# Three partial sums instead of two inside the scatter stage of a graph attention layer

**Profile.** How to read it: one execution, slowest core, us unless ns; L and a number is a source line. 1 busy time by engine, 2 the same in 40 slices (tenths; PEclk the granted TensorE clock), 3 DMA queues, 4 the chain that set the end, 5 groups by cost and what they waited for, 6 DMA issues and landing times. The chain is left out here.

```text
span 5422.2 us, 143976 instructions
## 1 busy us (share of the span) xinstructions
PE 4535.1 (84%) x35480; PEld 3646.7 (67%) x35865; DVE 4146.0 (76%) x11136; ACT 2744.1 (51%) x6463; POOL 3206.7 (59%) x3406
## 2 busy tenths in 40 slices
PE   8655566888888887899999899999898699889988
PEld 3544455666666666677777777777777477788887
DVE  7655555777777776778778788878877588899998
ACT  5333333444444444555555555555555243677776
POOL 3677777777777777777777777777777200000000
PEclk9888888999999999999999999999999899999999
DMA  6788866888888876777877877877877588999998
GB/s 208 183 252 251 252 194 215 267 264 262 266 261 262 252 209 201 226 238 237 244 235 239 246 237 238 243 235 239 245 237 232 161 219 219 258 259 258 265 265 230
DMA packets 1964810, 1288.09 MB, mean 238 GB/s; under 512 B 638970, under 2 KB 1857185, under 8 KB 1964700
## 3 DMA queue, kind: packets, MB, share of 16 engines
q1 hardware_dynamic: 1780245, 838.11, 59.6%
q0 software_dynamic: 154752, 435.99, 21.5%
q10 hardware_dynamic: 29704, 12.84, 0.9%
HBM read 716.22 MB, written 570.23 MB: 237 GB/s over the span
## 5 line engine op out<-in xcount | busy, mean ns | idle before, releaser
L1218 POOL DMA_INDIRECT slots<-rows,slot_i x3224 | 3114.7, 966 | 996.1 <-issue 909.3
L1277 PE MATMUL ps_row<-win,mixed 128*128 128x256 f32 x5840 | 1535.1, 409 | 283.4 <-ACT rows L1357 271.3
L1277 PEld LDWEIGHTS ps_row<-win,mixed 128*128 128x128 f32 x5840 | 1106.8, 202 | 487.5 <-ACT rows L1357 338.4
L1357 ACT ACTIVATE rows<-ps_row 128x512 f32<-128x512 f32 x1460 | 884.0, 606 | 110.2 <-PE ps_row L1277 109.7
L1354 ACT ACTIVATE rows<-lo_all 128x8 f32 (+1 forms) x403 | 87.3, 217 | 1535.5 <-DMA slots<-rows,slot_i 1535.5
L819 ACT ACTIVATE low<-ps_z 128x512 f32<-128x512 f32 x882 | 534.2, 606 | 542.9 <-PE ps_z L751 315.9
L1248 PE MATMUL ps_e<-ident,edges 128*128 128x128 f32 x3224 | 515.7, 285 | 292.1 <-ACT mixed L1346 197.1
L1248 PEld LDWEIGHTS ps_e<-ident,edges 128*128 128x128 f32 x3224 | 417.9, 147 | 460.7 <-ACT mixed L1346 208.1
L847 DVE TENSOR_TENSOR mid<-low,ps_z 128x512 f32<-128x512 f32 x882 | 602.8, 683 | 141.7 <-ACT low L819 114.0
L751 PE MATMUL ps_z<-onehot,q_bits 128*128 128x512 bf16 x2261 | 638.6, 382 | 22.1 <-DVE onehot L838 1.8
L838 DVE TENSOR_SCALAR onehot<-ps_ls,part 128x512 bf16<-128x512 bf16 x654 | 315.0, 482 | 360.0 <-ACT raised L792 181.7
(11 more groups left out here) (209 smaller groups left out, 6472.8 us busy)
## 6 DMA issues: line engine op xcount, KB each, us to landing
u_rows<-slots SPq DMA_DIRECT2D x1176, 258.0 KB, 3.4
edges<-edge_attr_dram SPq DMA_DIRECT2D x403, 256.0 KB
v_own<-slots SPq DMA_DIRECT2D x392, 258.0 KB, 3.9
q_bits<-qb_tab SPq DMA_DIRECT2D x882, 96.0 KB, 3.2
slots<-no_row SPq DMA_DIRECT2D x98, 528.0 KB
slots<-rows,slot_i POOLq DMA_INDIRECT x3224
early_v<-slots SPq DMA_DIRECT2D x196, 258.0 KB
slots<-no_row SPq DMA_DIRECT2D x98, 396.0 KB
```

The costliest lines, as they stand in the source:

```text
L1218: pool.indirect_dma_start(slots_tab[h], bass.IndirectOffsetOnAxis(slot_i[:, u, j:j + 1], 0), rows[:, u, j, :], None).then_inc(scattered[u] ...
L1277: last = pe.matmul(bank[:, j % 2, :], mixed[:, u % 2, j, :], win[:, u, :], start=True, stop=True)
L1357: nc.scalar.activation(rows[:, u, 2 * k:2 * k + 2, 0:2 * U0].rearrange("p j (a c) -> p j a c", a=2)[:, :, :, 0:D], row_bank(s, k).rearrang ...
```

**Starting point.**

| | before |
|---|---|
| median of 3 runs | 5416.53 us |
| profiled execution | 5423.98 us, span 5422.2 us |
| TensorE matmul busy | 4535.1 us (84%) |
| VectorE busy | 4146.0 us (76%) |
| ScalarE busy | 2744.1 us (51%) |
| GpSimd busy | 3206.7 us (59%) |
| moved by DMA | 1288.09 MB, mean 238 GB/s |

**Computes.**

```python
h = jnp.maximum(_layernorm(x, axis=-1), 0.0)              # x: 12500 x 128; 412500 edges
h2 = h @ Wn + bn;  q = h @ Wq + bq;  k = h @ Wk + bk;  v = h @ Wv + bv
eh = edge_attr_64 @ We + be
hmid = leaky_relu(concatenate([q[src], k[dst], eh]) @ A1 + b1)
scores = leaky_relu(hmid @ A2 + b2)
w = softmax(scores.mean(axis=-1), axis=0)                 # over all edges
out = segment_sum(w[:, None] * v[dst], src, num_segments=12500)
y = h2 + out
x = x + gamma * (y - mean(y)) / sqrt(var(y) + 1e-5) + beta
```

**Modification.** Pass 0 is summed alone, one unit in each of groups 136 to 233, with its own first maximum (of pass 0's scores), and its part is stored for every block. Passes 1 and 2 are summed together from group 240: 20 units and 10 blocks in 16 groups, where a group has none, one or two units. For each of their blocks the part of pass 0 is loaded again from `part_tab` and added, multiplied by exp(first maximum - second maximum), and the sum is stored over it. There are two part buffers and two semaphores in place of one. The maximum over partitions is spread by a matmul and a reduction on VectorE, in place of a reduction on GpSimd. The loops from group 256 on have bodies of 16 groups in place of 4. The last stage sums 6 units for each block in place of 7, and its ring of v buffers goes from 14 to 12.

```diff
@@ -29,13 +29,12 @@
 BODY = 8
 LEFT_BODY = 12
 LEFT_RING = 6
-SOONER = 2
+SOONER = 3
 LATE = PASSES - SOONER
-FOUND = 188
-SPREAD = 192
-RAISED = 200
-SUMS = 204
-OWN = 8
+ALONE = 136
+PAIRED = 240
+WIDER = 16
+OWN = 6
 VRING = OWN + LEFT_RING
 SPOTS = LATE
...
+            def closing(b):
+                return 8 * (b // 5) + CLOSED[b % 5]
+
+            def begun_at(n):
+
+                return closing(n // 2) if n % 2 == 0 else closing(n // 2 + 1) - 1
+
             def early_at(s):
 
-                n = s - SUMS
-                return (n, n // 2, n % UNROLL) if 0 <= n < SOONER * NT + 2 else None
-
-            def begins(early):
-
-                return early is not None and not (known(early[0]) and early[0] >= SOONER * NT)
-
-            def closes(early):
-
-                return early is not None and early[2] % 2 == 0 and not (known(early[1]) and early[1] == 0)
-
-            def early_row(b, q):
-
-                return place_of(q % 2, b)[1]
+                if ALONE <= s < ALONE + NT + 2:
+                    n = s - ALONE
+                    return Early(False, [(n, n, n % UNROLL)] if n < NT else [], (n - 1, (n - 1) % UNROLL) if 1 <= n <= NT else None,
+                                 (n - 2, n % 2) if n >= 2 else None)
+                if PAIRED <= s:
+                    units = [(n, n // 2, n % UNROLL) for n in range(2 * NT) if begun_at(n) == s - PAIRED]
+                    closed = [b for b in range(NT) if closing(b + 1) == s - PAIRED]
+                    stored = [b for b in range(NT) if closing(b + 1) == s - PAIRED - 1]
+                    return Early(True, units, (closed[0], closed[0] % 2) if closed else None, (stored[0], stored[0] % 2) if stored else None)
+                return None
+
...
-                    def load_early(n, b, q):
-
-                        if not (known(n) and n < UNROLL):
-                            sp.wait_ge(early_summed, b - 1)
-                            sp.sem_inc(passed, 1)
-                        sp.dma_start(early_v[:, q, :, :],
-                                     slots_tab[0][bass.ds(early_row(b, q), UNIT * P), :].rearrange("(c p) f -> p c f", p=P)[:, :, 0:U0]
-                                     ).then_inc(early_in[q // 2], 16)
+                    def load_early(early):
+
+                        for n, b, q in early.units:
+                            if early.paired:
+                                sp.wait_ge(early_summed, NT if known(n) and n < UNROLL else b + (NT - 1))
+                                sp.sem_inc(passed, 1)
+                            elif not (known(n) and n < UNROLL):
+                                sp.wait_ge(early_summed, n - (UNROLL - 1))
+                                sp.sem_inc(passed, 1)
+                            sp.dma_start(early_v[:, q, :, :],
+                                         slots_tab[0][bass.ds(early_row(early.paired, b, q), UNIT * P), :].rearrange("(c p) f -> p c f", p=P)[:, :, 0:U0]
+                                         ).then_inc(early_in[q // 2], 16)
+                            if early.paired and q % 2 == 0:
+                                if known(b) and b == 0:
+                                    for r in range(2):
+                                        sp.wait_ge(early_out[r], parts_out(False, NT - 2 + r, r) + 16)
+                                if not (known(b) and b < 2):
+                                    sp.wait_ge(early_copied, b + (NT - 1))
+                                    sp.sem_inc(passed, 1)
+                                sp.dma_start(part_first[:, q // 2, :], part_tab[:, bass.ds(b * D, D)]).then_inc(part_back[q // 2], 16)
 
...
-                    def sum_early(s, b, q):
-
-                        pe.wait_ge(early_spotted, b * 2)
-                        pe.wait_ge(early_weighed, b * 2)
+                    def spread_top(s, n):
+
+                        pe.wait_ge(early_ready, 5 * n + 1)
                         pe.wait_ge(based, s)
-                        for m in range(2):
+                        pe.matmul(ps_early, first_top[:, 3 * n:3 * n + 1].to_broadcast([P, P]), ident[:], start=True, stop=True,
+                                  skip_group_check=True)
+
+                    def sum_early(s, paired, b, r):
+
+                        n = 2 if paired else 1
+                        pe.wait_ge(early_spotted, b * n + (units_before(paired) + n))
+                        pe.wait_ge(early_weighed, b * n + (units_before(paired) + n))
+                        pe.wait_ge(based, s)
+                        for m in range(n):
                             for c in range(UNIT):
-                                last = pe.matmul(ps_early, early_spot[:, m, c, :], early_v[:, (q + 2 + m) % UNROLL, c, 0:D],
-                                                 start=(m == 0 and c == 0), stop=(m == 1 and c == UNIT - 1), skip_group_check=True)
+                                last = pe.matmul(ps_early, early_spot[:, (r + m) % 2 if not paired else m, c, :],
+                                                 early_v[:, (2 * r + m) % UNROLL if paired else r, c, 0:D],
+                                                 start=(m == 0 and c == 0), stop=(m == n - 1 and c == UNIT - 1), skip_group_check=True)
                         last.then_inc(early_summed, 1)
 
...
-                    def weigh_early(n, b, q):
-
-                        if known(n) and n == 0:
+                    def raise_early(n):
+
+                        at, shift = 5 * n + 2, first_top[:, 3 * n + 2:3 * n + 3]
+                        act.wait_ge(early_ready, at)
+                        nc.scalar.mul(shift, first_top[:, 3 * n + 1:3 * n + 2], -1.0 / H).then_inc(early_ready, 1)
+                        act.wait_ge(early_ready, at + 1)
+                        if n == 0:
+                            nc.scalar.activation(early_weight[:, 0:NT * UNIT], score[:, 0:NT * UNIT], ACT.Exp, bias=shift, scale=1.0 / H
+                                                 ).then_inc(early_ready, 1)
                             act.wait_ge(early_ready, 4)
-                        act.wait_ge(early_in[q // 2], b // 2 * 32 + 32 if known(b) else (b - q // 2) * 16 + 32)
+                            act.sem_inc(early_ready, 1)
+                        else:
+                            nc.scalar.activation(early_weight[:], score[:, NT * UNIT:3 * NT * UNIT], ACT.Exp, bias=shift, scale=1.0 / H
+                                                 ).then_inc(early_ready, 1)
+                            nc.scalar.activation(first_top[:, 6:7], first_top[:, 1:2], ACT.Exp, bias=shift, scale=1.0 / H
+                                                 ).then_inc(early_ready, 1)
+                            act.wait_ge(early_ready, 10)
+
+                    def weigh_early(paired, n, b, q):
+
+                        act.wait_ge(early_in[q // 2], early_loaded(paired, n, q))
                         for c in range(UNIT):
-                            at = b * UNIT + (q % 2 * (NT * UNIT) + c)
+                            at = b * UNIT + ((q % 2 * (NT * UNIT) if paired else 0) + c)
                             op = nc.scalar.activation(early_v[:, q, c, 0:D], early_v[:, q, c, 0:D], ACT.Copy, scale=early_weight[:, bass.ds(at, 1)])
                         op.then_inc(early_weighed, 1)
 
-                    def store_part(b):
-
-                        act.wait_ge(early_copied, b + 1)
-                        act.dma_start(part_tab[:, bass.ds(b * D, D)], early_part[:]).then_inc(early_out, 16)
+                    def store_part(paired, b, r):
+
+                        act.wait_ge(early_copied, b + (units_before(paired) + 1))
+                        act.dma_start(part_tab[:, bass.ds(b * D, D)], early_part[:, r, :]).then_inc(early_out[r], 16)
 
...
-                    def copy_part(b):
-
-                        if not (known(b) and b == 0):
-                            dve.wait_ge(early_out, b * 16)
-                        nc.vector.tensor_copy(early_part[:], ps_early).then_inc(early_copied, 1)
+                    def copy_part(paired, b, r):
+
+                        if paired or not (known(b) and b < 2):
+                            dve.wait_ge(early_out[r], parts_out(paired, b, r))
+                        if not paired:
+                            nc.vector.tensor_copy(early_part[:, r, :], ps_early).then_inc(early_copied, 1)
+                            return
+                        dve.wait_ge(part_back[r], (b - r) * 8 + (q_stored[2 + r] + 16))
+                        nc.vector.scalar_tensor_tensor(early_part[:, r, :], part_first[:, r, :], first_top[:, 6:7], ps_early, ALU.mult, ALU.add
+                                                       ).then_inc(early_copied, 1)
+
+                    def read_top(n):
+
+                        nc.vector.tensor_reduce(first_top[:, 3 * n + 1:3 * n + 2], ps_early, AX_X, ALU.max).then_inc(early_ready, 1)
 
...
-        BUNCHES = (1, 1, 1, 2, 2, 3, 3)
+        BUNCHES = (1, 1, 2, 2, 3, 3)
```

(165 more changed lines are left out.)

10 lines of the change are left out of this document (2 added, 8 removed).

**Forecast.** GpSimd's indirect DMAs were taken to pace the scatter stage and VectorE to bound the last stage. From 5416.5 us, 83 us of gain and 6 us of cost gave 5339.5, forecast as 5339 us, range 5322 to 5368.

**Outcome.** New time over old: 1.0366, so slower.

| | before | after |
|---|---|---|
| median | 5414.31 us (8 runs, 5410.43 to 5417.22) | 5610.85 us (8 runs, 5601.51 to 5621.26) |
| ratio after / before | | 1.0366, 95% interval 1.0354 to 1.0377 |
| span of the profiled execution | 5422.2 us | 5619.2 us |
| last indirect DMA of the scatter stage starts | 4253.1 us | 4523.2 us |
| last stage, start of the first one-hot matrix to start of the last matmul with `v_own` | 4655.1 to 5406.2 us | 4924.8 to 5604.7 us |

The last rows of the table split the 197 us between the spans: the scatter stage ends 4523.2 - 4253.1 = 270.1 us later, the last stage takes 679.9 us in place of 751.1, so 71.2 us less, and the scoring between them takes 402 us in both.

What follows compares the result with a forecast made beforehand.

Steps and rivals of the forecast that it cites:

- the paired part: Paired sums in the scatter stage: 1.25 units a group add under 0.3 us to TensorE, GpSimd's lead absorbs most unevenness; 2 us.
- the whole scatter stage: Cost side of the forecast: 4 us for the higher DMA share plus 2 us for the paired part, 6 us together.
- the compute engines run ahead: Scatter stage, third stretch: GpSimd waited only 33.9 us for ScalarE, ScalarE 598.4 us for rows to be written.
- The last stage: VectorE's stage: 98 units, 294 one-hot matrices fewer at 0.287 or 0.277 us each, a gain of 81 to 84 us.
- The DMA: Scatter stage where empty slots are still written: early sums raise the share from 0.87 to 0.97; 4 us allowed.
- The strongest way to the other side: Groups from 136: TensorE over 10.15 us, saturated DMA delays loads; 0.33 us a group, 88 us, near 5422 us; slower 0.04.
- The loop bodies: Experiments' rival, paired stage: bodies of 16 groups cost instruction loading; leaving out the reload would still give 5600 us; no chance given.

**Why the prediction was wrong.**

The forecast was 5339 us; the kernel took 5610.85 us. The main cause is the place of one wait in SyncE's order of loads. In the paired sums each block's part of the first pass is loaded again, and SyncE issues that load only when VectorE has copied out the sum of the block two before, which frees the buffer. This wait stood ahead of the next group's loads of edges, window and score rows, and SyncE issues one after the other. With the reload and its wait moved behind the load of the block's second unit, and all work, bytes and loop bodies kept, the kernel took 5362.42 us, 248 us less than the changed kernel and 0.9914 of the time before. With the reload taken out and its wait kept, it took 5574.61 us; with both out, 5365.4 us. So the wait alone, where it stood, cost 209 us.

**Which step failed.** The prediction priced the paired part at 2 us and the whole scatter stage at 6 us, since "the compute engines run ahead" of GpSimd. The stage took 270 us more: what it had wrong is the overlap, that the lead of the other engines would absorb the uneven groups. The rows for that step were busy times and ScalarE's 598.4 us of waiting for writes, a lead of 3.7 us for a group. They describe the lead of the engines as long as loads arrive. The prediction never read the waits of SyncE's queue, and it didn't weigh the new wait on it. Before, SyncE already stood for TensorE's sum of a block:

```profile
SPq L1124 <- PE ps_rank L1305: 515.7, 64, 10.2
```

That was 515.7 us of the stretch from 2800 to 4100 us, without harm: blocks closed every second group, and TensorE never stood for a group's edges. The change left less time in two ways. Blocks close after 2, 2, 1, 2 and 1 groups, and the new wait ends later in a group. In one stall of the changed kernel TensorE's sum ended at 3090.6 us, and SyncE was through the wait for it at 3090.92 us; VectorE came to the copy only at 3096.12 us, behind its other work of the group, and SyncE was through the second wait at 3096.73 us. The edges went out at 3097.43 us, when TensorE had been without work since 3094 us; it stood for 6.9 us.

Both ways are needed for the large loss. From group 244 to 397, 38 of the 39 stalls of over 2 us fall on two of every eight groups, 7.2 and 6.8 us on average, and these are the groups whose edges stand behind the loads of a block that begins only one group after the block before. At the other blocks the new wait stands in the same place and TensorE doesn't stall like this. With the reload left out, the uneven blocks stay, and the stalls at the same groups are 2.6 and 1.7 us.

**The last stage.** The mechanism was right: 98 units and 294 one-hot matrices fewer, VectorE still the bound (607.72 us busy of 650). The term was mis-sized: 71 us, not 81 to 84. An instruction taken out was worth 71.2 / 294 = 0.242 us, less than the mean of 0.277 us that was used.

**The DMA.** Right: while the empty slots were still being written (1500 to 1880 us), the share rose from 0.87 to 0.98, where 0.97 was forecast, and GpSimd issued 300 indirect DMAs in 380 us as before. The 4 us allowed for it were not needed.

**The paired part without the misplaced wait.** Also underpriced: with the reload moved, it took 1684.1 us in place of 1654.3, 30 us more where 2 us were forecast. The groups from 136 to 239 took 8 us less, so the scatter stage cost 21 us more where 6 us were forecast. This kernel's 5362.42 us lie within the range of 5322 to 5368 us, but the gain is smaller than forecast: 47 us against the 5409.6 us of the kernel before, measured beside it, where 77 us were forecast. What the 30 us are isn't settled. TensorE still waited 73.3 us for edges from 2800 to 4100 us (72.3 us with the reload left out), and every stall of over 2 us fell on the same two groups in eight. This speaks for the wait on TensorE's sum at the blocks that begin one group after another, but no run took it away.

**The strongest way to the other side** was a time near 5422 us, with 0.33 us more for each of the 267 groups from 136 on. It had the right link in part, late in-order loads, but the wrong cause, a saturated DMA and TensorE full in groups with two units. The DMA share fell to 0.73 in the stretch that lost time, and TensorE was busy 1043.40 of 1300 us there, where before it was 1175.16 us. The groups from 136 to 239, where this rival put a part of the loss, lost nothing.

**The loop bodies.** Bodies of 16 groups in place of 4 were a rival too: the instruction queues moved 2.61 and 1.88 MB after the change, 0.51 and 0.64 before. The kernel with the reload moved keeps these bodies and moves as much (2.59 and 1.88 MB), at 0.9914 of the time before, so they are not the main cause. The Trainium skill, "Runtime: NRT & Kernel Launch", section "Instruction fetch mechanics", says that a taken branch to code outside the pages held forces a fetch, and so a stall. No run here isolates such a stall. What the bodies cost is a part of the 30 us above, unless something else in that part gained.

**The clock.** The stalls also cost after they end. The granted clock, mean 0.99 from 2800 to 4100 us before, was 0.92 after. In two neighbouring stretches of 10 us (the second begins within a stall):

```profile
3280.00:3290.00 10.00, 7.66 (x71) 6.13 (x64) 7.45 (x21) 5.61 (x16) 7.56 (x9) 0.98 0.49 162
3290.00:3300.00 10.00, 5.19 (x19) 4.29 (x20) 4.21 (x8) 1.69 (x3) 5.22 (x6) 0.50 0.83 230
```

0.50 is the lower of the two levels, 1.2 GHz. Around the stall at 3095 us eight matmuls of the rows took 1.95 us before it and 3.58 us right behind it. The Trainium skill, "TensorE: Matmul & The Clock Gate", section "What's actually happening", says that the array drops to half its clock after idling; the trace agrees with its 0.50. With the reload moved the mean was 0.98 again. How much of the 270 us the lower clock makes, no run separates.

**What to carry to other kernels.**

Here an engine issued all loads in order, and one wait held up every load behind it. So a new load is priced by what its wait is for, when in the step that ends, and what stands behind it: put it where its buffer has long been free. In an uneven schedule look at the tightest place, not at the mean: here nearly all of TensorE's standing for edges fell on two groups in eight. Read the waits of that queue before pricing a change that adds to it, and judge them by whether the loads behind them come late, not by their total, which was 515.7 us without harm before and 340.8 us with 209 us of harm where the new wait was added alone.

**What the runs showed of the hardware that was not expected.**

The scatter stage ran at a DMA share of 0.98 after the change, from 1500 to 1880 us, with 292 GB/s moved, and at 0.87 with 261 GB/s before it. It didn't slow for that: GpSimd issued 300 indirect DMAs in the 380 us both times. A share near 1 was no sign of a bound there.
